# GpSimd prepares dt and u of the next unit ahead of its product with C in the fifth step of a unit

### Which function is being tuned?

```python
xi = silu(conv1d(x @ in_proj_w.T) + conv_b)
dt, Bm, Cm = split(xi @ x_proj_w.T, [8, 24])      # widths 8, 16, 16
dt = softplus(dt @ dt_w.T + dt_b)
dA = exp(dt[..., None] * A)                       # 16 states per channel
dBu = (dt * xi)[..., None] * Bm[:, :, None, :]
h_t = dA_t * h_(t-1) + dBu_t                      # 32 tokens long
y_t = sum over the 16 states of h_t * C_t
y = (y + xi * D) * silu(z);  out = y @ out_w.T
```

### What was edited?

In the fifth step of a unit, `prep` of the next unit is put ahead of the product with C instead of behind it. No instruction is added, dropped or resized, and the order within `prep` stays.

```diff
             for step in range(STEPS):
                 if step % 4 == 0:
                     times_b(step + 3)
+                if step % 8 == 4 and step // 8 + 1 < UNITS:
+                    prep(step // 8 + 1)
                 if step < STEPS - LAST:
                     times_c(step)
-                if step % 8 == 4 and step // 8 + 1 < UNITS:
-                    prep(step // 8 + 1)
```

### Where does the old version spend its time?

The page is one execution under the profiler, slowest core; times in us unless marked ns, Lnnn a source line. Parts: engine busy times, 40 slices in busy tenths (PEclk is TensorE's granted clock), DMA queues, the critical chain, the costliest instruction groups (busy, mean ns, idle before and its releaser), DMA issues.

```text
span 1094.0 us, 8789 instructions
## 1 busy us (share of the span) xinstructions
PE 863.2 (79%) x2435; PEld 404.6 (37%) x2435; DVE 922.0 (84%) x846; ACT 596.7 (55%) x970; POOL 872.1 (80%) x323
## 2 busy tenths in 40 slices
PE   5748988998898798889988988898897765007992
PEld 4213333433343243333333433333333334007992
DVE  6179999999999999999999999999999954605774
ACT  1455757674766667566756574766654333103551
POOL 3069999999999999999999999999999900372441
PEclk9779999999999999999998999999898886557997
DMA  3334346565565655565653535353653400011224
GB/s 86 149 163 192 132 186 189 194 182 205 158 228 166 216 201 166 192 168 195 185 192 146 202 118 215 113 212 155 234 191 117 135 1 1 22 53 52 64 65 129
DMA packets 58051, 163.31 MB, mean 149 GB/s; under 512 B 6548, under 2 KB 36644, under 8 KB 41620
## 3 DMA queue, kind: packets, MB, share of 16 engines
q1 hardware_dynamic: 55076, 158.03, 42.2%
q0 software_dynamic: 2272, 4.67, 1.3%
q10 hardware_dynamic: 656, 0.07, 0.0%
HBM read 147.00 MB, written 15.75 MB: 149 GB/s over the span
## 4 chain that ended last, share of the span: by engine, by line
DVE 33%; POOL 23%; PE 18%; issue 17%; ACT 5%; DMA 2%; DVEq 1%; SPq 0%; POOLq 0%; ACTq 0%
DVE ring L767 21%; POOL ring L437 11%; DVE ring L752 7%; PE y_ps L1097 6%; PE work L1047 3%; POOL dt L414 3%; POOL slot_rows L482 3%; POOL u L417 3%; POOL ring L428 3%; PE da_ps L1192 2%; PE y_ps L1200 2%; ACT da_ps L595 1%; ACT L542 1%; PE da_ps L995 1%; ACT L546 1%
## 5 line engine op out<-in xcount | busy, mean ns | idle before, releaser
L437 POOL TENSOR_TENSOR ring<-ring,c_rep 128x2048 f32<-128x2048 f32 x127 | 572.4, 4528 | 28.4 <-DVE ring L767 28.3
L767 DVE TENSOR_TENSOR_SCAN ring<-da_ps,ring 128x1024 f32<-128x1024 f32 x256 | 570.5, 2269 | 5.3 <-ACT da_ps L595 5.3
L1097 PE MATMUL y_ps<-ring,ident 128*128 128x512 f32 x1024 | 486.6, 622 | 72.1 <-POOL ring L437 72.0
L595 ACT ACTIVATE da_ps<-dt,decay 128x512 f32<-128x512 f32 x512 | 330.0, 681 | 166.4 <-DVE ring L767 165.8
L1097 PEld LDWEIGHTS y_ps<-ring,ident 128*128 128x128 f32 x1024 | 197.1, 198 | 352.4 <-issue 231.8
L752 DVE TENSOR_TENSOR ring<-u_ps,b_rep 128x2048 f32<-128x2048 f32 x96 | 217.6, 2267 | 28.3 <-ACT u_ps L572 14.8
L428 POOL TENSOR_TENSOR ring<-u,b_rep 128x2048 f32<-128x2048 f32 x32 | 145.2, 4538 | 0.0
L1047 PE MATMUL work<-xpad,w_conv 128*128 128x512 f32 x256 | 127.1, 642 | 22.3 <-ACT xi L532 20.9
L677 ACT ACTIVATE ring<-da_ps,ring 128x128 f32<-128x128 f32 x156 | 44.5, 368 | 77.9 <-PE da_ps L1192 74.6
L1047 PEld LDWEIGHTS work<-xpad,w_conv 128*128 128x128 f32 x256 | 50.8, 204 | 94.9 <-issue 63.2
L488 POOL DMA_INDIRECT y_rows<-ring,idx_i x39 | 37.7, 967 | 54.5 <-DVE ring L968 54.0
(11 more groups left out here) (190 smaller groups left out, 660.3 us busy)
## 6 DMA issues: line engine op xcount, KB each, us to landing
b_rep<-bc_rows SPq DMA_DIRECT2D x64, 1024.0 KB, 4.7
c_rep<-bc_rows SPq DMA_DIRECT2D x64, 1024.0 KB, 4.8
slot_rows<-pad_row SPq DMA_DIRECT2D x8, 1096.5 KB, 11.6
ring<-slot_rows SPq DMA_DIRECT2D x39, 64.5 KB, 1.8
xpad<-in_L_ffn_W_dram SPq DMA_DIRECT2D x1, 2048.0 KB, 11.4
c_rep<-y_rows SPq DMA_DIRECT2D x8, 256.0 KB, 4.8
bc_rows<-xdbl SPq DMA_DIRECT2D x16, 64.0 KB, 1.9
out_dram<-b_rep SPq DMA_DIRECT2D x4, 256.0 KB, 2.5
```

What stands on the lines that cost most here:

```text
L437: pool.tensor_tensor(ring[:, step % RING, :], ring[:, step % RING, :], c_rep[:, g, :], ALU.mult).then_inc(cmul_done, 1)
L595: act.activation(da_ps[:, CH * (2 * p + i):CH * (2 * p + i) + CH], dt[:, n % 2, d, :], ACT.Exp, scale=decay[:, place(n)[0], d, s:s + 1]).t ...
L767: dve.tensor_tensor_scan(h, a, h, 0.0, ALU.mult, ALU.add).then_inc(scan_done, 1)
L1097: ins = pe.matmul(y_ps[d][:, :], ident[:, :], ring[:, step % RING, CH * i:CH * i + CH], start=False, stop=(SG * g + i == S - 1))
```

### How fast was the old version?

| What | Before |
|---|---|
| Median of the timed runs | 1093.06 us |
| The profiled execution's own time; its span | 1096.03 us; 1094.0 us |
| VectorE busy | 922.0 us (84%) |
| GpSimd busy | 872.1 us (80%) |
| TensorE busy, matmuls | 863.2 us (79%) |
| ScalarE busy | 596.7 us (55%) |
| Mean granted TensorE clock | 0.907 |
| GpSimd's first `prep`; last product with C | starts at 52.52 us; ends at 874.05 us |

### What did the forecast say?

The prediction took GpSimd and VectorE, nearly full and waiting for each other in a ring through u, to bound the kernel. Removing about 1.0 us of GpSimd's wait per unit gives about 15 us, 14 counted: 1079 us, range 1075 to 1087 us.

### What happened to the run time?

New time over old: 1.0368, so slower.

The changed kernel is slower: 1134.86 us, the median of six runs (1128.08 to 1135.41), against 1092.97 us before (six runs, 1091.81 to 1097.23). The ratio is 1.0368, 95% interval 1.0338 to 1.0397. The profiled execution took 1128.08 us with a span of 1126.0 us; it is the fastest of the six, and the other five show a mean granted clock of 0.878 to 0.881 instead of 0.885.

The account below looks back on a forecast made before the run.

Parts of the forecast that it names:

- VectorE's wait of 1.03 us per unit for the copy of u: VectorE, ahead of its first product with B of the next unit: this 1.03 us wait goes, some 3 us to spare.
- the softplus was ready: Ahead of the moved prep: the softplus's last part ends at 550.64, before the overtaken product's start at about 555.08.
- GpSimd's own work: GpSimd's work per unit without its wait for the scan: claimed to stay 49.85 us.
- The path through u that the prediction drew: Ring of scan, GpSimd's products, prep, copy of u, VectorE's eight steps, scan; the change takes 4.5 us out.
- I see about 1 to 2 us of slack there before the next exponentials are late: TensorE's sum of the product delayed 4.9 us and the fill behind it: 1 to 2 us of slack claimed.
- the way to a slower kernel: Less slack on TensorE: exponentials and scan late by some 0.5 us more than saved per unit, near 1100 us; slower 0.06.
- nearly all of GpSimd's wait goes: GpSimd's wait for the scan: 1.0 us a unit on average saved, about 15 us over 15 units.
- two full engines, GpSimd and VectorE: Both nearly full, holding each other up; without waits both claimed to average about 49.85 us a unit.
- the forecast 1079 us: Whole kernel after the change: 1079 us, 1075 to 1087 us; faster by over 0.5% with 0.82.
- the forecast 14 us: Saving from GpSimd's wait: about 15 us over 15 units, of which the prediction counted 14.

### Why was the prediction wrong?

**The cause of the loss.** The kernel got 3.7% slower, 41.9 us. GpSimd now makes one product with C of every unit 4.9 us later, and TensorE, which sums it, has the second fill for x (convolution matmuls of a later unit, whose result ScalarE copies out) behind that sum in its list. ScalarE's next exponentials come, in ScalarE's list, after the copy out of that fill, and VectorE's scan needs them. While TensorE waits for the late product its clock falls, which makes the sum longer as well. In the trace of the changed kernel the product ends at 534.76, the sum takes 5.5 us, the fill 3.4 us, ScalarE can go on at 543.85, and the scan starts at 545.83 after a wait of 2.83 us, in a place where VectorE had no wait before. TensorE stays behind after that: in every second unit a later scan waits 1.60 us for exponentials (0.74 us before). With the fill put ahead of the sum on TensorE, and the product as late as in the changed kernel, the time was 1095.8 us, level with before (ratio 0.999, 0.9966 to 1.0015). That run shows the cause: it is the order of the two groups on TensorE together with the later product, not the later product alone.

**What held.** VectorE's wait of 1.03 us per unit for the copy of u went to zero, the softplus was ready when GpSimd came to it, and GpSimd's own work stayed at about 49.8 us a unit. The path through u that the prediction drew agrees with the run in which only the addition to dt was moved ahead: u came no earlier, and the time stayed (0.9995, 0.9968 to 1.0023).

**The step that failed first: "I see about 1 to 2 us of slack there before the next exponentials are late".** The prediction saw that the late product delays its sum and the fill behind it, but worked out no duration for either. There was no slack; the scan came 2.83 us late in that unit of the trace. Two terms use it up.

The first is the length of the two groups. Four matmuls of a sum or a fill take 3.4 us at full clock. In a unit of the kernel before, the product that the change delays ends at 508.35; 4.9 us later is about 513.2. With sum and fill in a row, both at full clock, ScalarE would have got the fill at 513.2 + 3.4 + 3.4 = 520.0 us, where it got it at 518.2. A copy (0.7 us) and two exponentials (1.3 us) later it is 522.0, and the scan, 1.03 us earlier than its 522.58, was to start at 521.55. By this estimate the slack is gone and the scan 0.45 us late, which would have taken a part of the saving but made no loss. The Trainium skill, "FP8 and Floating Point Precision", section "TensorE Precision Notes", counts four passes through the array for a true FP32 product; the trace agrees, with 3.43 us for four matmuls of 512 columns at 2.4 GHz, about four cycles a column.

The second term, which the prediction put at nothing, is the granted clock. TensorE waits 5.5 us for the late product, its clock falls from 1.00 to 0.50 in that time, and the sum takes 5.5 us (5.8 us in the next unit) instead of 3.6 us. The Trainium skill, "TensorE: Matmul & The Clock Gate", section "What's actually happening", describes these two states, 1.2 GHz for an array that was idle and 2.4 GHz for a busy one; the trace agrees, with 0.50 and 1.00. With 0.45 us and these 2.06 us (5.49 - 3.43) the scan would be 2.5 us late, near the 2.83 us of the trace. With extra matmuls in that pause the sum took 3.6 us again, and the kernel 1114.7 us (ratio to before 1.0173, 1.0119 to 1.0227), about 20 us less than the changed kernel, although these matmuls held the sum back by some 1.5 us. How much of the 41.9 us the low clock costs by itself no run shows; over the trace the 14 late sums took 30 us more than at full clock, which is an estimate of it.

**The size.** The prediction named this path as the way to a slower kernel, with some 0.5 us of net loss per unit and 1100 us, so the way was right and its price too low. The trace has 53.90 and 52.57 us for two neighbouring units where it was 51.25 and 50.43 us, 2.4 us a unit. Over 14 units that is 33.6 us, which accounts for the 32 us between the profiled executions (1126.0 and 1094.0 us). The median of the runs grew by 10 us more; that the same path costs more in the runs without a trace is likely and not shown.

**The step that failed second: that nearly all of GpSimd's wait goes.** It was worked out from two full engines, GpSimd and VectorE. TensorE is a third. With the fill out of the way the forecast 1079 us still did not come: units of 49.8 us took turns with units of 51.6 to 53.5 us, in which VectorE's gate (y times silu(z)) waited 1.2 to 3.0 us for a sum behind the output product (y times out_w); in the one read closely TensorE had by then worked without a pause for more than 20 us. With most of the output product left out as well, all units but the first took 49.8 to 50.4 us and the kernel 1077.0 us (0.9839, 0.9806 to 0.9872). From the second unit's addition to dt to the last this was 699.3 us, against 713.0 us in the kernel before: 13.7 us less, close to the forecast 14 us. The same cut in the kernel before brought 0.9 us there and 3 us in all (0.9969). So the saving on GpSimd and VectorE is real, and without that cut TensorE takes it back in every second unit.

### What carries over to other kernels?

When a step is moved later on one engine, follow it into the list of the engine that consumes it and look at what stands behind it there: that work is delayed too, although it needs nothing from the step. Cost that stretch at the clock which the consumer will have after the longer wait, and group by group from the timeline, where one matmul may be several instructions. A saving worked out from the two fullest engines needs the third one's timeline unit by unit as well, because its average share (79% for TensorE here) hides units in which it never pauses.

### What was not expected of the hardware?

The two orders on TensorE swap their worth with GpSimd's order: sum first took 1093 us with the old order of GpSimd and 1135 us with the new one, fill first 1125 us and 1096 us. Added work made a kernel faster: three more matmuls per unit, 2.9 and 4.5 us of TensorE's time in the two units read, took about 20 us off; they fell into a pause, and the granted clock was back at 1.00 when the late sum came.
